# Waits for landed rows between the attention's early gathers, during the mixing of rows

**Profiler page.** How to read it: one execution, slowest core, us unless ns; L and a number is a source line. 1 busy time by engine, 2 the same in 40 slices (tenths; PEclk the granted TensorE clock), 3 DMA queues, 4 the chain that set the end, 5 groups by cost and what they waited for, 6 DMA issues and landing times. The chain is left out here.

```text
span 4098.0 us, 47338 instructions
## 1 busy us (share of the span) xinstructions
PE 3118.7 (76%) x13799; PEld 2350.2 (57%) x13800; DVE 2064.2 (50%) x5095; ACT 772.4 (19%) x1562; POOL 1143.2 (28%) x1204
## 2 busy tenths in 40 slices
PE   3899979979989645999939954667667676776596
PEld 2577768868877533888825533545445454553384
DVE  7999923323334450000056634666666666665144
ACT  0122212222222331233303310000000000003131
POOL 3700000000000024000040034666666666620304
PEclk8999989989999756999969975777767677776798
DMA  2722255534420014122133223344344443413123
GB/s 77 286 96 96 96 135 129 129 104 130 130 82 0 1 50 130 59 69 77 56 78 127 116 90 98 108 112 120 106 113 119 113 123 113 123 36 100 59 84 98
DMA packets 321692, 406.51 MB, mean 99 GB/s; under 512 B 42535, under 2 KB 261521, under 8 KB 318129
## 3 DMA queue, kind: packets, MB, share of 16 engines
q1 hardware_dynamic: 249536, 227.87, 17.8%
q0 software_dynamic: 55792, 159.24, 13.8%
q10 hardware_dynamic: 16256, 18.10, 1.4%
HBM read 282.57 MB, written 122.54 MB: 99 GB/s over the span
## 5 line engine op out<-in xcount | busy, mean ns | idle before, releaser
L496 PE MATMUL counts_acc<-onehot_lo,onehot_key 128*128 128x400 bf16 x2000 | 363.9, 338 | 48.8 <-DVE onehot_key L478 48.7
L2470 POOL DMA_INDIRECT relations_or_ring<-relation_rows,table_row x280 | 278.7, 995 | 426.9 <-SPq L2244 258.2
L475 DVE TENSOR_SCALAR onehot_lo<-node_ids,source_lo 128x800 bf16<-128x800 int16 x1000 | 357.9, 432 | 0.0
L496 PEld LDWEIGHTS counts_acc<-onehot_lo,onehot_key 128*128 128x128 bf16 x2000 | 268.4, 139 | 148.3 <-DVE onehot_key L478 88.1
L2610 PE MATMUL att_po<-att_near,att_onehotT 128*128 128x64 f32 x1568 | 242.4, 307 | 90.3 <-issue 83.2
L607 PE MATMUL agg_agg<-xn_or_ring,agg_slab 128*128 128x257 f32 x1250 | 278.8, 382 | 26.2 <-DMA agg_slab<-edge_counts 26.2
L607 PE MATMUL agg_agg<-x_gnn,agg_slab 128*128 128x257 f32 x1250 | 277.2, 381 | 19.5 <-DMA agg_slab<-edge_counts 19.5
L2470 POOL DMA_INDIRECT tables_or_ring<-relation_rows,table_row x252 | 249.0, 988 | 148.2 <-issue 72.9
L2470 POOL DMA_INDIRECT xn_or_ring<-relation_rows,table_row x252 | 251.1, 996 | 133.8 <-issue 71.7
L2610 PEld LDWEIGHTS att_po<-att_near,att_onehotT 128*128 128x128 f32 x1568 | 225.4, 222 | 99.8 <-issue 98.8
L607 PEld LDWEIGHTS agg_agg<-xn_or_ring,agg_slab 128*128 128x128 f32 x1250 | 238.7, 191 | 62.1 <-DMA agg_slab<-edge_counts 26.2
(11 more groups left out here) (507 smaller groups left out, 5127.4 us busy)
## 6 DMA issues: line engine op xcount, KB each, us to landing
agg_slab<-edge_counts SPq DMA_DIRECT2D x50, 1600.0 KB, 8.0
edge_counts<-counts_out SPq DMA_DIRECT2D x100, 400.0 KB, 2.3
relation_rows<-tables_or_ring SPq DMA_DIRECT2D x25, 1056.0 KB, 3.9
att_targets<-targets SPq DMA_DIRECT2D x28, 896.0 KB
wide_w<-L_ffn_W ACTq DMA_DIRECT2D x14, 1024.0 KB, 7.1
expert_rows_in<-blank_rows POOLq DMA_DIRECT2D x34, 256.0 KB
expert_rows_out<-blank_rows POOLq DMA_DIRECT2D x33, 256.0 KB
ffn_xin<-expert_rows_in SPq DMA_DIRECT2D x31, 256.0 KB
```

The costliest lines, as they stand in the source:

```text
L475: nc.vector.tensor_scalar(oh_lo[:, k, j, :], c.nodes[:, 0:LO], lo[:, ds(at + j, 1)], None, ALU.is_equal)
L496: mm = nc.tensor.matmul(acc[:, k, h, 0:HALF_LO], oh_key[:, k, :, j], oh_lo[:, k, j, h * HALF_LO:(h + 1) * HALF_LO], start=False, stop=Fals ...
L2470: self.nc.gpsimd.indirect_dma_start(self.slots[p % RING][:, j, :], None, self.rows_of, bass.IndirectOffsetOnAxis(ap=self.c.row[:, n:n + 1] ...
```

**Starting point.**

| what | value |
|---|---|
| median of 3 runs, not profiled | 3804.57 us (3804.05 to 3808.92) |
| span of the profiled execution | 4098.0 us |
| POOL busy in the span | 1143.2 us, 28% |
| gathers of table rows (L2470) | 784 (280 + 252 + 252) |
| one gather on POOL, median | 946 ns |
| q0 (software_dynamic): packets, MB | 55792, 159.24 |

**Task.**

```python
h_all = jnp.einsum('nf,rof->rno', x, W).reshape(r, n, h, d)   # the table: a row per node and relation
h_src = h_all[edge_type, src]                                 # gathered, one row of the table per edge
h_dst = h_all[edge_type, dst]
scores = leaky(einsum(h_src, attn_src) + einsum(h_dst, attn_dst))
w = exp(scores - segment_max(scores, dst)); w = w / segment_sum(w, dst)[dst]
out = jax.ops.segment_sum(h_src * w[..., None], dst)

kv = jnp.einsum('bhsd,bhse->bhde', k, v) / S                  # the context, from normed keys and values
ga = jnp.einsum('bhsd,bhde->bhse', q, kv)
mix = ga @ wo.T + bo

x = x + _L1_gnn_ref(xn, ...) + _L1_mix_ref(xn[None], ...)[0]
```

**Patch.** After every eighth of the 40 early gathers (numbers 7, 15, 23, 31 and 39, counted from 0) POOL waits until all gathers issued so far into that gather's slot have landed. Gathers 7, 15 and 23 lie in the first slot, 31 and 39 in the second. After the first three the wait covers every gather before it; gathers 24 to 27 of the first slot have no wait of their own. The last wait stands at the end of POOL's work in the block.

```diff
             @block.gpsimd
             def _(pl):
                 for n in range(ahead):
                     gather.fetch(n)
+                    p, j = n // PART, n % PART
+                    if n % (2 * MGRP) == 2 * MGRP - 1:
+                        pl.wait_ge(gather.landed[p], 16 * (j + 1))
```

**Estimate beforehand.** The prediction took POOL's gathers, not the mixing, to end the block, so its five waits count: 3804.6 + 11 for the waits less 2 for slack gives 3814 us, between 3788 and 3822.

**Outcome.** The kernel needs nearly the same time, 0.26% more.

| | median us | range | runs |
|---|---|---|---|
| before, measured with it | 3806.53 | 3804.05 to 3810.94 | 9 |
| after | 3816.82 | 3814.71 to 3823.24 | 9 |

The ratio is 1.0026 with a 95% interval of 1.0016 to 1.0035, which is 6 to 13 us more: slower by 10.3 us between the medians, a small difference of 0.3%, but one whose interval excludes no change. The profiled execution of the changed kernel spans 3813.4 us.

What follows compares the result with a forecast made beforehand.

Steps and rivals of the forecast that it cites:

- The choice against the profile: Mixing block: the profile's standstill belongs to the profiled execution; without it 50 us of gathers outlast about 36 us of mixing.
- The price of a drain: POOL's early gathers: each added wait costs 2.2 to 2.5 us with the semaphore, 11 to 12.5 us for five.
- The slack: End of the mixing block: slack remaining on POOL takes 2 us off the cost of the waits.
- That POOL's delay passes to the end in full: Mixing block: POOL ends it, so its waits count in full, 11 us less 2 us of remaining slack.
- The way to the other side: Mixing block: piled-up gathers cause the standstill, each drain resets it; 61 instead of 80 us, about 3786 us; faster 0.31.

**Why the prediction was right, and where its terms missed.**

**The main cause.** The change acts in the block that mixes the rows, where POOL issues the attention's first 40 gathers. Each of the five added waits for landed rows leaves POOL without an issue for about 2.1 us, where two gathers otherwise stand 0.30 us apart. POOL is the last engine of that block, so the waits lengthen it from 54.51 to 63.53 us, and all of the 9.0 us reaches the end; the timed difference is 10.3 us (interval 6 to 13). Waits at the same places on a mark already met left the time alone (ratio 1.0001), and a wait behind each of the 40 gathers cost 71 us.

**The choice against the profile: right.** The profile before, 4098.0 us long, showed the mixing ending the block with 30.63 us of slack on POOL, and read alone it says that the waits are free. The prediction set that span beside the timed 3804.57 us and trusted the sum of the work instead: 36 us of mixing against 50 us of gathers. A second profile of the same kernel, 3803.4 us long, shows the mixing done after 35.4 us and POOL's 40 gathers after 50.1 us. But the 293 us are not what profiling costs, as the prediction and the section on the profile before could be read: other profiled executions took 3805.04 us (the kernel before) and 3815.09 us (the changed one), no longer than the medians. That one execution was disturbed, in its attention (177 us longer) even more than in this block (26 us longer).

**The price of a drain: too high.** A drain is the wait until the gathers issued so far have landed. The prediction read it as 2.3 us, from an issue that ends at 2437.70 and DMA traffic that is zero from 2440 on, then added a semaphore and came to 2.2 to 2.5 us net of the 0.30 us that it replaces. Measured: gaps of 2.06 to 2.21 us less 0.30 us, so 1.83 us on the average of four, and 1.79 us for the fifth at the barrier, 9.1 us in all where 11 us was forecast. The term that was mis-sized is this price. In stretches finer than the 4 us that were read, the last bytes in the profile before had moved by 2439.05, 1.35 us after the issue's end; the 2.3 us thus already held about 0.95 us in which nothing moved, and the semaphore was counted on top of it.

**The slack: not there.** The prediction took 2 us off for what slack remains. None remained: with 50.1 us of issue against 35.4 us of mixing, POOL was last by some 15 us before the first wait was added. This error and the one above cancel by luck: 11 less 2 gives the 9 us that the block was measured to grow by. Of the 2.8 us by which 3816.8 us lies above the forecast of 3814 us, 2.0 us come from the kernel before, whose median over 9 runs is 3806.53 us. The timed difference of 10.3 us leaves about 1 us that the block does not hold; it is less than what the stretches outside the block and the attention differ by from one profile to another (2778.2 us in one of the kernel before, 2781.2 us with the five waits already met).

**That POOL's delay passes to the end in full: right.** The attention's 744 gathers took 970.71 us after the change and 970.72 us before. Where 100 added VectorE additions made the mixing end the block instead, the waits cost nothing that shows: 82.48 against 82.41 us for the block, 3835.14 against 3836.99 us for the kernel.

**The way to the other side: refuted.** It held that gathers pile up, hold up the mixing, and are let go by each drain, for 3786 us. In the second profile of the kernel before, tiles go on every 1.08 us right beside the gathers, with no wait in POOL's row, so there was nothing for a drain to cure. Its sum also took the 80 us block of the disturbed execution off the time of executions whose block is 54.51 us long. Why TensorE and the engines behind it stood still in the disturbed execution was not found out.

**A page beside it.** The Trainium skill, page "DMA: Bandwidth & Descriptors", section "Anatomy of one DMA — SWDGE (gpsimd) path", gives such a DMA a fixed cost of about 2.0 us, most of it the confirmation that the last byte has landed, plus its bytes at 436 GB/s. From that page a gather of 135 KB would be estimated at 2.3 us. The trace agrees roughly in the sum and not in the split. A single gather drained alone left a gap of 2.10 us from the end of its issue, and 3.04 us from its start. Of the 2.10 us, 0.64 us passed before its bytes moved, 0.70 us while they moved (193 GB/s), and 0.76 us from there to the next issue. No run varied the size of a gather, so what a wait would cost behind a larger one is not shown.

**What to carry to other kernels.**

A wait for landing between DMAs of one issuing engine costs, each time, the way of the last DMA from its issue to its landing, here 1.8 us net whether one gather or eight had been issued since the last wait. It was free only where another engine ended the stage, and one look at who reaches the barrier last decides that. In a next stage that has no slack to make it up, as here, each such microsecond arrives at the end. Before slack is read off a profile, set its span beside the timed runs: a span 8% longer than every timed run is a profile of another situation, and a sum of durations from an undisturbed stretch of it (1.08 us a tile) is the better guide.

**What was not expected of the hardware.**

The way over the barrier depends on who is last. In the kernel before, with POOL as the last engine, POOL's last issue ended at 2421.94 and VectorE began the attention at 2425.82, 3.9 us later, though the kernel holds no wait for the landing there. With VectorE last, after 100 additions put behind the mixing, 0.62 us passed between its last instruction and the same first instruction of the attention:

```profile
2408.52 45.89 DVE L2313 TENSOR_TENSOR mix_h<-mixing_or_onehot 128x256 f32<-128x256 f32 x100
2455.04 0.26 DVE L2700 MEMSET att_row<- 1x240 f32 x1 [0.62 <-PEq L2244]
```

What POOL does in the 3.3 us between was not tried. That it is not the landing of its last gather is argued from two numbers: a wait for that landing would have been free there, and it added 1.79 us; and the DMA moved nothing from 2423.50 to 2425.70.
